# The G product of a CIN tower as two 64-row matmuls in two row groups, with the sums over d as a column of ones

### Which function is being tuned?

```
e = stack([tbl_f[ids[:, f]] for f in 64 fields])            # (b, 64, 16)
x = e
for W, b in layers:                                          # three layers
    z = einsum('bhd,bfd->bhfd', x, e).reshape(B, h*f, d)
    x = einsum('oc,bcd->bod', W, z) + b[None, :, None]
    outs.append(x.sum(axis=2))                               # sum over d
h = concatenate(outs + [dense_ctx])                          # (b, 400)
y = relu(relu(h @ W_top1 + b_top1) @ W_top2 + b_top2) @ W_top3
```

### Which lines change?

The mask repeats every 64 rows, and the block-diagonal operand holds 4 samples x 65 columns: 64 fields and a column of ones from the mask, written once. Each G product becomes two matmuls of 64 rows and 260 columns, one on rows 0 to 63 into the G bank, the other on rows 64 to 127 into the bank of `small_ps`. The ScalarE copy becomes two. The mask matmuls (L769) and their copy in each chunk go; the sums are copied once in four chunks from `g_sb`. G products stand after units 14, 20, 26, 32 (before: 20, 25, 30, 34), their copies after batches 4, 5, 7, 8 (before: 5, 6, 7, 8). The two x0 transposes use one 128-column place in `small_ps`, after units 42 and 47 (before: both after 29), each with a copy of its own after batches 10 and 12. In the tail the first two G products come earlier and the parts of the top layer that need the sums come after the third layer.

```diff
-G_AFTER = {20: 0, 25: 1, 30: 2, 34: 3}
-X0T_AFTER = 29
+HB = GPQ // 2
+GF = FIELDS + 1
+HP = P // 2
+G_AFTER = {14: 0, 20: 1, 26: 2, 32: 3}
+X0T_AFTER = {42: 0, 47: 1}
...
-MAKE_BD_AFTER = {1: (0,), 3: (1,), 5: (2,), 6: (3,)}
-COPY_G_AFTER = {5: 0, 6: 1, 7: 2, 8: 3}
-COPY_X0T_AFTER = 7
+MAKE_BD_AFTER = {1: (0,), 2: (1,), 4: (2,), 5: (3,)}
+COPY_G_AFTER = {4: 0, 5: 1, 7: 2, 8: 3}
+COPY_X0T_AFTER = {10: 0, 12: 1}
...
-        x0bd = sb("x0bd", [P, 2, GPQ, FIELDS])
-        g_sb = sb("g_sb", [P, FIELDS, GB])
+        x0bd = sb("x0bd", [P, 2, HB, GF])
+        g_sb = sb("g_sb", [P, GF, GB])
...
-        x0t_ps = small_ps[:, 0:2 * P]
-        s2_ps = small_ps[:, 2 * P:2 * P + CB]
-        g_ps = pb("g_ps", [P, GPQ * FIELDS])
+        x0t_ps = small_ps[:, 3 * P:4 * P]
+        g_ps = pb("g_ps", [P, NC])
 
-        g_last_ps = [g_ps, acc0]
+        g_halves = [g_ps[:, 0:HB * GF], small_ps[:, 0:HB * GF]]
+        g_last_halves = [g_halves, [acc0[:, 0:HB * GF], y_dve_ps[1][:, 0:HB * GF]]]
...
-        x3_ps = small_ps[:, 3 * P:3 * P + GB]
+        x3_ps = g_ps[:, 3 * P:3 * P + GB]
...
             def copy_g(g, c, q):
 
                 act.wait_ge(g_done, at(g, c, NQ, q + 1 - NQ))
-                bank = g_last_ps[q % 2] if isinstance(g, int) and GC * g + c == NCHUNK else g_ps
-                b = (c - 1) % GC * CB + q * GPQ
-                nc.scalar.activation(g_sb[:, :, b:b + GPQ].rearrange("p f b -> p b f"),
-                                     bank[:].rearrange("p (b f) -> p b f", f=FIELDS),
-                                     ACT.Copy).then_inc(g_ready, 1)
-
-            def copy_s2(g, c):
-
-                act.wait_ge(s2_done, at(g, c, 1, 0))
-                nc.scalar.activation(sums[:, 1, bass.ds(at(g, c, CB, -CB), CB)], s2_ps, ACT.Copy)\
+                halves = g_last_halves[q % 2] if isinstance(g, int) and GC * g + c == NCHUNK else g_halves
+                for half in range(2):
+                    b = (c - 1) % GC * CB + q * GPQ + half * HB
+                    last = nc.scalar.activation(g_sb[:, :, b:b + HB].rearrange("p f b -> p b f"),
+                                                halves[half].rearrange("p (b f) -> p b f", f=GF), ACT.Copy)
+                last.then_inc(g_ready, 1)
+
+            def copy_s2(g):
+
+                act.wait_ge(g_ready, NQ * GC * g + NQ * GC)
+                nc.scalar.activation(sums[:, 1, bass.ds(GB * g, GB)], g_sb[:, FIELDS, :], ACT.Copy)\
                     .then_inc(s2_ready, 1)
...
+            for i in range(2):
+                nc.vector.tensor_copy(x0bd[:, i, :, FIELDS:GF], mask.unsqueeze(2)).then_inc(x0bd_ones, 1)
...
                 nc.vector.tensor_tensor(
-                    x0bd[:, q % 2, :, :],
-                    x0t_sb[:, par, q // 2, col:col + FIELDS].unsqueeze(1).to_broadcast([P, GPQ, FIELDS]),
-                    mask.unsqueeze(2).to_broadcast([P, GPQ, FIELDS]), ALU.mult).then_inc(x0bd_ready, 1)
+                    x0bd[:, q % 2, :, 0:FIELDS],
+                    x0t_sb[:, par, q // 2, col:col + FIELDS].unsqueeze(1).to_broadcast([P, HB, FIELDS]),
+                    mask.unsqueeze(2).to_broadcast([P, HB, FIELDS]), ALU.mult).then_inc(x0bd_ready, 1)
...
-                if q == 0:
-
-                    pe.wait_ge(x2_step, LAST_BLOCK + FOLDS if last else steps_before(g, c, 0, "fold1", done=True))
-                    for e in range(NQ):
-                        mm = nc.tensor.matmul(s2_ps[:, e * GPQ:(e + 1) * GPQ], x2t[:, par, e, :], mask,
-                                              start=True, stop=True)
-                    mm.then_inc(s2_done, 1)
-                elif not (last and q == 1):
+                halves = g_last_halves[q % 2] if last else g_halves
+                if last and q == 0:
+                    pe.wait_ge(x2_step, steps_before(NG - 1, GC - 1, NQ - 1, "fold1", done=True))
+                elif last and q == 1:
+                    pe.wait_ge(y_dve, BATCHES * NCHUNK)
+                elif last and q == NQ - 1:
+                    pe.wait_ge(x2_step, LAST_BLOCK + FOLDS)
+                if q == 0 and not last:
+                    pe.wait_ge(x2_step, steps_before(g, c, 0, "fold1", done=True))
+                if q > 0 and not (last and q == 1):
                     pe.wait_ge(g_ready, at(g, c, NQ, q - NQ - (1 if last else 0)))
                 pe.wait_ge(x0bd_ready, at(g, c, NQ, q + 1 - NQ))
-                nc.tensor.matmul(bank[:], x2t[:, par, q, :], x0bd[:, q % 2, :, :].rearrange("p b f -> p (b f)"),
-                                 start=True, stop=True).then_inc(g_done, 1)
+                for half in range(2):
+                    rows = slice(half * HP, (half + 1) * HP)
+                    mm = nc.tensor.matmul(halves[half], x2t[rows, par, q, :],
+                                          x0bd[rows, q % 2, :, :].rearrange("p b f -> p (b f)"),
+                                          start=True, stop=True)
+                mm.then_inc(g_done, 1)
...
-                    if k != NCHUNK - 1 and u == X0T_AFTER:
-                        transpose_x0((c + 1) % GC, g + (c + 1) // GC + 1)
+                    if k != NCHUNK - 1 and u in X0T_AFTER:
+                        m = X0T_AFTER[u]
+                        if m == 0 and k != 0:
+                            pe.wait_ge(g_ready, at(g, c, NQ, 0))
+                        if m == 1:
+                            pe.wait_ge(x0t_half_ready, at(g, c, 1, 1))
+                        transpose_x0((c + 1) % GC, g + (c + 1) // GC + 1, m)
...
+                if m >= M1 - 2:
+                    make_g(NG - 1, GC, m - (M1 - 2))
+            for q in range(2, NQ):
                 make_g(NG - 1, GC, q)
-                if q > 0:
-                    pe.wait_ge(s2_ready, NCHUNK)
-                    top1(q - 1, 1)
-            top1(M1 - 1, 1)
             for p in range(W2P):
                 use_w2(NG - 1, p)
+            pe.wait_ge(s2_ready, NG)
+            for m in range(M1):
+                top1(m, 1)
```

More of the change, by code:

```diff
@@ L141, in cin_tower @@
         const_sb = sb("const_sb", [P, GPQ + P + 2])
-        mask = const_sb[:, 0:GPQ]
+        mask = const_sb[:, 0:HB]
         ident = const_sb[:, GPQ:GPQ + P]
@@ L175, in cin_tower @@
         ids_sb = acc[:, 0, 0:NCHUNK * GATHERS].bitcast(I32)
-        w1_raw = g_sb
+        w1_raw = g_sb[:, 0:FIELDS, :]
         w0b_sb = batch_sb[:].rearrange("p a b n -> p (a b n)")[:, 0:(T0 - 1) * H]\
@@ L243, in cin_tower @@
         x0t_done = sem("x0t_done")
+        x0t_half_done = sem("x0t_half_done")
+        x0t_half_ready = sem("x0t_half_ready")
         x0t_ready = sem("x0t_ready")
@@ L249, in cin_tower @@
         x0bd_ready = sem("x0bd_ready")
-        s2_done = sem("s2_done")
         s2_ready = sem("s2_ready")
+        x0bd_ones = sem("x0bd_ones")
         g_done = sem("g_done")
@@ L423, in _, with copy_x0t @@
                 nc.scalar.activation(w1h[:, fs, :], w1_raw[:, fs, :], ACT.Copy).then_inc(w1h_ready, 1)
[L425 to L428, removed]
+            def copy_x0t(par, m, done):
+                if m == 0:
+                    act.wait_ge(x0t_half_done, done - 1)
+                    nc.scalar.activation(x0t_sb[:, par, m, :], x0t_ps, ACT.Copy).then_inc(x0t_half_ready, 1)
+                else:
+                    act.wait_ge(x0t_done, done)
+                    nc.scalar.activation(x0t_sb[:, par, m, :], x0t_ps, ACT.Copy).then_inc(x0t_ready, 1)
             def make_x1(g, c):
@@ L444, in _ @@
             act.wait_ge(x0t_first_done, 1)
-            nc.scalar.activation(x0t_sb[:, 0, 0, :], x0t_ps[:, 0:P], ACT.Copy).then_inc(x0t_first_ready, 1)
+            nc.scalar.activation(x0t_sb[:, 0, 0, :], x0t_ps, ACT.Copy).then_inc(x0t_first_ready, 1)
             make_half_x1(0, x1_first_ready)
             act.wait_ge(x0t_done, 1)
-            nc.scalar.activation(x0t_sb[:, 0, 1, :], x0t_ps[:, P:2 * P], ACT.Copy).then_inc(x0t_ready, 1)
+            nc.scalar.activation(x0t_sb[:, 0, 1, :], x0t_ps, ACT.Copy).then_inc(x0t_ready, 1)
             def copy_g(g, c, q):
                 act.wait_ge(g_done, at(g, c, NQ, q + 1 - NQ))
-                bank = g_last_ps[q % 2] if isinstance(g, int) and GC * g + c == NCHUNK else g_ps
-                b = (c - 1) % GC * CB + q * GPQ
-                nc.scalar.activation(g_sb[:, :, b:b + GPQ].rearrange("p f b -> p b f"),
-                                     bank[:].rearrange("p (b f) -> p b f", f=FIELDS),
-                                     ACT.Copy).then_inc(g_ready, 1)
-            def copy_s2(g, c):
-                act.wait_ge(s2_done, at(g, c, 1, 0))
-                nc.scalar.activation(sums[:, 1, bass.ds(at(g, c, CB, -CB), CB)], s2_ps, ACT.Copy)\
+                halves = g_last_halves[q % 2] if isinstance(g, int) and GC * g + c == NCHUNK else g_halves
[7 more added lines that the diff above has]
+                nc.scalar.activation(sums[:, 1, bass.ds(GB * g, GB)], g_sb[:, FIELDS, :], ACT.Copy)\
                     .then_inc(s2_ready, 1)
@@ L496, in chunk @@
```

(49 more changed lines are left out.)

### Where does the old version spend its time?

How to read it: one execution, slowest core, us unless ns; L and a number is a source line. 1 busy time by engine, 2 the same in 40 slices (tenths; PEclk the granted TensorE clock), 3 DMA queues, 4 the chain that set the end, 5 groups by cost and what they waited for, 6 DMA issues and landing times.

```text
span 1166.7 us, 17913 instructions
## 1 busy us (share of the span) xinstructions
PE 1122.3 (96%) x4502; PEld 790.3 (68%) x4502; DVE 1016.6 (87%) x1599; ACT 910.5 (78%) x3207; POOL 349.8 (30%) x292
## 2 busy tenths in 40 slices
PE   0889999999999999999999899999999999999999
PEld 0756667676768676676767667666666876676656
DVE  2678999999997799999998599999999689999970
ACT  3457888888886788897987579888888678889961
POOL 7888887413415032240707006060000000000000
PEclk9989999999999999999999999999999999999999
DMA  7765343333435333432334523233333623212020
GB/s 264 149 139 110 74 100 77 80 74 79 112 79 148 85 70 75 93 79 71 84 101 112 124 66 79 65 95 78 77 101 85 163 56 77 73 36 84 1 108 1
DMA packets 70573, 105.75 MB, mean 91 GB/s; under 512 B 11233, under 2 KB 28897, under 8 KB 69570
## 3 DMA queue, kind: packets, MB, share of 16 engines
q1 hardware_dynamic: 54066, 85.55, 29.3%
q10 hardware_dynamic: 8208, 16.86, 4.9%
q0 software_dynamic: 8192, 2.11, 1.9%
HBM read 100.28 MB, written 4.20 MB: 90 GB/s over the span
## 4 chain that ended last, share of the span: by engine, by line
PE 82%; ACT 6%; issue 5%; DVE 4%; DMA 2%; POOL 1%; SPq 0%; DVEq 0%; ACTq 0%
PE acc L728 18%; PE y_act_ps L818 13%; PE y_act_ps L822 12%; PE y_act_ps L820 12%; ACT batch_sb L488 6%; PE small_ps L790 5%; PE g_ps L775 5%; PE y_dve_ps L822 4%; PE y_dve_ps L818 4%; PE y_dve_ps L820 4%; DVE batch_sb L668 2%; DVE part L633 1%; PE small_ps L769 1%; PE acc L739 1%; PE y_act_ps L844 1%
## 5 line engine op out<-in xcount | busy, mean ns | idle before, releaser
L488 ACT ACTIVATE batch_sb<-y_act_ps,x0t_sb 128x128 f32<-128x128 f32 x3072 | 826.1, 439 | 176.2 <-PE y_act_ps L822 174.4
L818 PE MATMUL y_act_ps<-w1h,x1h 128*128 128x512 f32 x768 | 355.0, 462 | 7.0 <-issue 4.4
L392 POOL DMA_INDIRECT xg<-in_table,rows_chunk x256 | 329.0, 1285 | 75.8 <-issue 73.6
L668 DVE SCALAR_TENSOR_TENSOR batch_sb<-y_dve_ps,x0t_sb,batch_sb 128x128 f32<-128x128 f32 x1024 | 287.2, 344 | 71.6 <-PE y_dve_ps L822 71.4
L822 PE MATMUL y_act_ps<-w1h,x1l 128*128 128x512 f32 x768 | 302.9, 394 | 0.0
L820 PE MATMUL y_act_ps<-w1l,x1h 128*128 128x512 f32 x768 | 301.6, 393 | 0.0
L728 PE MATMUL acc<-z,w_sb 128*128 128x512 f32 (+1 forms) x510 | 244.1, 598 | 4.6 <-issue 4.6
L693 DVE TENSOR_TENSOR acc<-acc,batch_sb 128x1536 f32<-128x1536 f32 x128 | 224.7, 1755 | 8.5 <-ACT batch_sb L488 0.8
L818 PEld LDWEIGHTS y_act_ps<-w1h,x1h 128*128 128x128 f32 x768 | 145.1, 189 | 88.4 <-issue 36.5
L633 DVE TENSOR_REDUCE part<-acc 128x128 f32<-128x1536 f32 x64 | 183.4, 2865 | 0.0
L820 PEld LDWEIGHTS y_act_ps<-w1l,x1h 128*128 128x128 f32 x768 | 145.3, 189 | 47.3 <-issue 24.6
(11 more groups left out here) (71 smaller groups left out, 523.8 us busy)
## 6 DMA issues: line engine op xcount, KB each, us to landing
xs<-x_scratch SPq DMA_DIRECT2D x256, 256.0 KB
w_sb<-in_w ACTq DMA_DIRECT2D x52, 256.0 KB, 4.1
g_sb<-in_w SPq DMA_DIRECT2D x2, 2048.0 KB, 15.0
xg<-in_table,rows_chunk POOLq DMA_INDIRECT x256, 6.3
x_scratch<-xg SPq DMA_DIRECT2D x64, 64.0 KB, 2.7
xi<-x_scratch SPq DMA_DIRECT2D x30, 128.0 KB
batch_sb<-in_w ACTq DMA_DIRECT2D x3, 1024.0 KB, 6.9
xs<-x_scratch SPq DMA_DIRECT2D x15, 128.0 KB
```

The source lines that it names most:

```text
L392: nc.gpsimd.indirect_dma_start(out=xg[:, s, j * DIM:(j + 1) * DIM], out_offset=None, in_=table, in_offset=bass.IndirectOffsetOnAxis(ap=row ...
L488: last = nc.scalar.activation(batch_sb[:, b, i, n * H:(n + 1) * H], y_act_ps[i][:, n * H:(n + 1) * H], ACT.Copy, scale=scale_of(par, q, f))
L668: last = nc.vector.scalar_tensor_tensor(out=slot, in0=y_dve_ps[j % 2][:, n * H:(n + 1) * H], scalar=scale_of(par, q, f), in1=slot, op0=ALU ...
L818: nc.tensor.matmul(y_ps[:], x1h[:, par, cols], w1h[:, fs, :].rearrange("h f o -> h (f o)"), start=True, stop=False)
```

### How long did it take before?

| what | value |
|---|---|
| time, median of 3 runs | 1165.24 us (1162.5 to 1171.95) |
| the profiled execution, its time | 1168.57 us |
| the profiled execution, its span | 1166.7 us |
| granted TensorE clock, mean | 0.994 |
| PE busy | 1122.3 us (96%) |
| DVE busy | 1016.6 us (87%) |
| ACT busy | 910.5 us (78%) |
| POOL busy | 349.8 us (30%) |
| chain that ended last, by engine | PE 82%, ACT 6%, issue 5%, DVE 4%, DMA 2% |

### What happened to the run time?

Run time went up by 1.8%.

The changed kernel takes 1188.89 us (median of 4 runs, 1186.26 to 1190.57), the kernel before 1163.87 us beside it. The ratio is 1.0181, 95% interval 1.0121 to 1.0241: it is slower, by 1.2 to 2.4%. The profiled execution has a span of 1188.8 us at a granted clock of 0.993.

A forecast was written before the change was run, and what follows sets the result against it. TensorE was taken to bound the kernel where the change acts; 1.0 - 0.89 + 1.6 = 1.7 us a chunk, 26 us over 15, less about 3 us in the tail, gave 1188 us, range 1150 to 1204.

The forecast's parts named there:

- TensorE bounds the kernel, and a chunk's difference counts 15 times: Around G, TensorE (96% busy) runs its matmuls back to back, so time changed in a chunk counts about 15 times.
- The mask matmuls are worth 0.89 us a chunk: Per chunk, removing the mask matmuls saves 0.79 us, and the longer G product behind them 0.10: 0.89 us.
- A G product would rise from 0.86 to 1.1 us, 1.0 us a chunk: Each G product, split into four 260-column passes, goes from 0.86 to 1.1 us; four add 1.0 us a chunk.
- the visit to 64 rows: At each G product, changing the row count to 64 and back costs 0.39 us, taken from the first-layer matmul.
- strongest other way: At G, both halves fully overlap, cost is unchanged, no waits come; 0.89 us a chunk and the tail gained: 1149 us.
- Two waits of 0.8 us a chunk: Before the second and fourth G products, TensorE waits about 0.8 us for ScalarE's copies: 1.6 us a chunk.
- About 3 us back in the tail: In the tail, where the sums' matmuls go and G starts earlier, about 3 us are gained.

### Why was the prediction right, and which of its terms were off?

The prediction was 1188 us, slower; 1188.89 us was measured. The main cause of the loss is what it named: a G product now waits for ScalarE's copy of the product before it, twice a chunk, 30 times, 32.5 us in all in the changed kernel's profile against 0.5 us before. With the copies of the first and third product placed one batch earlier, and nothing else altered, the changed kernel took 1152.97 us, 1.6% less than the kernel before; with the new places alone put into the kernel before it took 1207.63 us against 1170.06.

The closeness of the total is partly luck. Over 15 chunks the product's cost was put 15 us too high and the waits 10 us too low; the tail gave back 2 us less than forecast, and 3.8 us came at places where the prediction had nothing.

- **TensorE bounds the kernel, and a chunk's difference counts 15 times.** Right. The chunk grew from 64.16 to 65.44 us, which makes 19.2 of 22.1 us. Of the other 3 us, 1.3 had come before the second chunk, where no G product runs yet, and about 2.5 in the chunks with the third layer and at the turns of the loop; the tail gave back 0.9. Of the 2.5 us, waits that the profiles list make up about 2: in those chunks TensorE waited 0.7 and 0.8 us for a transfer of third-layer weights, a wait that the profile before does not list, and 5.1 us in two turns of the loop where it was 4.4. Behind one of these turns each kernel has one chunk that is about 3 us longer than its others (68.64 us in the changed kernel, 66.95 before): there the granted clock was 0.66 from 400 to 410 us in the changed kernel, and 0.76 and 0.90 from 660 to 680 us in the kernel before. In the difference these two about cancel.
- **The mask matmuls are worth 0.89 us a chunk.** Right: without them and their copy the kernel before had chunks of 63.23 instead of 64.16 us, 0.93 less, and took 1155.85 us against 1170.06.
- **A G product would rise from 0.86 to 1.1 us, 1.0 us a chunk.** This was the failing step. It took 0.65 us for the passes, on the guess that only two of the four run side by side, and added 0.39 us for the visit to 64 rows, from a 64-row matmul that runs alone. In the trace both passes of both halves run side by side, and the pair costs 0.84 us, the visit included. So the product's extra cost is zero. The passes were the mis-sized part: two slots of 0.22 us, as they stand apart in the tail, and a visit of 0.39 would make 0.83. The prediction's strongest other way had this full overlap; its second half, that the waits don't come, did not come true. The Trainium skill, "TensorE: Matmul & The Clock Gate", Part 3 on packing small matmuls, states that small matmuls placed in different parts of the array run concurrently, each further one about 4 ns later; the trace agrees that they run side by side, with starts 10 ns or less apart in the pair at 548 us. "TensorEngine Tiling (Array Packing)" of the Trainium skill, Key Properties, states that changing the tiling mode drains the engine; the trace fits that with 0.32 us instead of 0.23 into the pair and 0.34 instead of 0.23 from the first to the second matmul behind it.
- **Two waits of 0.8 us a chunk.** The place was right, the size too small. At one of them the product could have run at 554.87 us and started at 556.18: 1.31 us. The other of that chunk cost 0.95: the product stood 1.27 us behind the matmul before it, where 0.32 is the distance without a wait.

```profile
569.27 0.39 PE L839 MATMUL y_act_ps<-w1h,x1l 128*128 128x512 f32 x1
570.54 0.48 PE L790 MATMUL g_ps<-x0bd,x2t 64*128 64x260 f32 x1 [0.88 <-ACT g_sb L464]
```

Without the waits the chunk was 2.24 us shorter (63.20 against 65.44). The 0.8 us is 2.2 us for ScalarE, from the end of the unit behind which the copy is queued to the end of the copy, less 1.4 for two units. The kernel before showed 2.6 us for that way, with the sums' small copy in it; the prediction set out from that and took 0.4 off, naming the sums' copy, which goes. But ScalarE began the G copy 0.08 us behind the start of the sums' copy, in the kernel before:

```profile
544.04 0.25 ACT L462 ACTIVATE sums<-small_ps 128x32 f32 x1
544.12 1.18 ACT L455 ACTIVATE g_sb<-g_ps 128x512 f32<-128x512 f32 x1
```

In the changed kernel the way took 2.66 us at the longer wait (553.40 to 556.06) and 2.30 at the other. The copies themselves, about 1.1 us for both, are no longer than the one copy of 1.15 us was.

- **About 3 us back in the tail.** About 0.9 came. The mask matmuls and the last products are shorter there. But the four matmuls of the top layer that need the sums used to stand between the products, and now stand behind the third layer, from 1174.28 to 1177.71 us, and TensorE waits 0.75 and 1.13 us for the last copies.

In sum: predicted 1.0 - 0.89 + 1.6 = 1.7 us a chunk, measured 0 - 0.93 + 2.24 = 1.3.

### What carries over to other kernels?

When one engine fills a single bank again and again, and another must copy it out each time, check every fill: add up, from the unit behind which the copy is queued, how far the copying engine lags and how long its copy takes, and compare that with the time to the next fill. Here a product stood two units, 1.4 us, behind that unit, while ScalarE needed 2.3 to 2.7 us to the end of its copy. With the copies one batch later than need be, the kernel lost 1.8%; with two of them one batch earlier it gained 1.6%. Moving a copy earlier cost nothing as long as the product that it reads was already there.

And price a small matmul by its distance to the next in the chain: the 8-column mask matmuls took a tenth of a microsecond each, eight records a chunk, and leaving them out with their copy made the kernel 1.3% shorter.

### What was not expected of the hardware?

Two float32 matmuls of 64 rows in the two row groups, each in two passes, run pass beside pass, although the program orders the whole matmul of the first half ahead of the second half's. At 548 us in the changed kernel the first passes start at 548.16 and 548.17, the second ones at 548.49 both. Four records of 260 columns take two time slots, 0.33 us apart there, after 128-row work. In the tail, where two such products stand one behind the other, the slots after the first are 0.22 us apart, so the change from 128 to 64 rows is paid once. TensorE's timeline of the changed kernel:

```profile
1152.72 0.48 PE L790 MATMUL acc<-x0bd,x2t 64*128 64x260 f32 x1
1152.72 0.48 PE L790 MATMUL y_dve_ps<-x0bd,x2t 64*128 64x260 f32 x1
1153.04 0.38 PE L790 MATMUL acc<-x0bd,x2t 64*128 64x260 f32 x1
1153.05 0.38 PE L790 MATMUL y_dve_ps<-x0bd,x2t 64*128 64x260 f32 x1
1153.26 0.38 PE L790 MATMUL g_ps<-x0bd,x2t 64*128 64x260 f32 x1
1153.27 0.38 PE L790 MATMUL small_ps<-x0bd,x2t 64*128 64x260 f32 x1
```

A wait costs a 128-row float32 product more than its idle time: with the new places alone put into the kernel before, such a product took 1.12 us after a wait, against 0.86 without one. The 64-row pair after a wait has the same steps as without one (0.32 us between its passes, 0.32 to the matmul behind it). Why the two differ was not tested.
